# Four row norms at the head of each MLP, taken together on ScalarE: a transformer block on eight cores

## The chip, the cores and the metric

The kernel runs on the 8 cores of one Trainium2 chip, one sequence of a batch of 8 on each, with no traffic between the cores. The metric is the time of one execution in microseconds of device time, of the slowest core. A core has five engines with queues of their own, which meet only at semaphores: TensorE (PE, matmuls and transposes), VectorE (DVE), ScalarE (ACT, functions looked up in tables, which have to be loaded first), GpSimd (POOL) and SyncE (SP, which here only issues DMAs).

## What is computed

Every core takes x (2048 x 1024) through one attention layer and two layers of local attention and MLP. Cut to what matters:

```python
def reference(x, ...):
    x = _layernorm(x + attention(x))            # 16 heads, rope
    y = x
    for l in range(2):
        y = layer(y, ...)
    return _layernorm(x + y)

def layer(x, ...):
    h = shift_token(x)                          # half of the features from the row before
    q, k, v = split(h @ wqkv)
    x = x + local_attention(q, k, v) @ wo       # windows of 512 rows
    h = shift_token(x)
    h = (h - mean(h)) / sqrt(var(h) + 1e-05) * lg + lb
    a, g = split(h @ w1 + b1)                   # 2 x 2730
    return x + (a * gelu(g)) @ w2 + b2
```

## The kernel before

The 2048 tokens are 16 "rows" of 128 tokens; four rows are a window of 512. A hand-written planner, class Plan, sets the order on all engines: it makes a list of steps, and each engine's program walks that list and issues for each step what concerns it. A step has transposes, a unit of attention (qk), jobs for PE (done), values (av), an MLP tile (mlp), a row of the second matmul (w2) and extras (ex). Extras are put ahead by `self.later[step].append(...)`. Within a step, DVE and ScalarE do evictions of jobs first, then the extras, then the eviction of the MLP tile.

Jobs that matter here, with `t` the row: "o" is the output projection of the local attention, in two halves of 4 matmuls (L1196), which DVE adds to the row (L1468) and takes the first half's statistics of (L1471). The row is spilled to DRAM, and its second half is read back shifted by one token (SyncE, L786 and L790). Then come

- "L1": DVE's statistics of the second half (L1376) and their joining to mean and variance, `mv` (L1380), and on ScalarE the roots, `rstd` = exp(-0.5 ln(var + eps)) (L1564, L1566);
- "L2": DVE's norm of the row in two operations (L1394, L1398), into a bf16 row;
- "h": PE's 8 transposes of that row (L1177), which ScalarE copies into the transposed activations XW (L1609).

The first matmul of the MLP (L1229) goes by tiles of 128 hidden features by 512 tokens, 16 matmuls each (8 for the value, 8 for the gate). ScalarE evicts the gate with gelu (L1582), DVE multiplies the value with it (L1337). A window's tiles need the "h" of its four rows. The tiles stand in pairs of PSUM banks, three pairs for the first nine tiles, so tile i needs the evictions of tile i - 3. The first nine tiles are three feature blocks by windows 0 to 2: tiles 0 and 1 stand ahead of the output projections of rows 12 to 15, tiles 2 to 8 between their norms; tiles 9, 10, 11 are window 3, and need row 15's "h". Softmax exponentials are L1520, the logarithms and exponentials that divide a finished chunk are L1550, L1551 and L1553, and DVE copies a chunk from PSUM with L1276 and divides it with L1268 and L1269. gelu and the pair of ln and exp are in different tables; the compiler puts a load (ACT_TABLE_LOAD) wherever the other table is needed, and the profile gives it the line of the function behind it.

Stage 0 rows ("W", the first attention) and stage 3 rows (the last norm) use the same "L1" and "L2" extras.

Of the kernel before, what the change touches and what calls it, by code (L numbers as in the profile page):

```python
# [168 lines left out]
def layer_units(w):  # L169


    if w > 0:
        return LAYER_TILES
    return [LAYER_TILES[0], LAYER_TILES[1], LAYER_TILES[2][:1]]


class Plan:
# [87 lines left out]
    def follow(self, job, now):  # L265

        kind, l, a, b = job
        if kind == "s" and b == 3:
            self.later[now + 1].append(("G1", 0, a))
            self.later[now + 3].append(("G2", 0, a))  # L270
        elif kind == "W" and b == 1:
            self.later[now + 1].append(("L1", 0, a))
            self.lns.append((now + 3, 0, a, "X"))
        elif kind == "o" and b == 1:
            self.later[now + (4 if a < 12 else 3)].append(("L1", l + 1, a))
            self.lns.append((now + (6 if a < 12 else 5), l + 1, a, "h"))
        elif kind in "kq":
            self.later[now + 1].append(("SQ", l, job))
            if kind == "q":
                self.norms.append((now + 2, l, a, b))  # L280
# [94 lines left out]
    def layer(self, l):  # L375
        self.begin.append(self.now())
        self.wide = True
        rows = [j for j in self.queue if j[1][0] == "W"]
        self.queue = [j for j in self.queue if j[1][0] != "W"]
        self.window_jobs(l, 0)  # L380

        for i, j in enumerate(rows):
            self.queue.insert(min(i + i // 2 + 1, len(self.queue)), j)
        for w in range(NW):
            if w + 1 < NW:
                self.window_jobs(l, w + 1)
            rest = LP * len(layer_units(w))
            for c in range(LP):
                n = len(self.chunks)
                self.chunks.append(("l", l, w, c))  # L390
                tiles = layer_units(w)
                for i in range(len(tiles)):
                    while not self.unit_ready(l, w, c):
                        if self.norms and self.norms[0][0] <= self.now():
                            self.norm(8)
                        else:
                            self.step(8)
                    self.wide = False
                    fill = max(4, -(-self.mm_left() // rest))
                    rest -= 1  # L400
                    self.norm(fill // 2)
                    u = len(self.units)
                    self.units.append((n, i, i == 0, i == len(tiles) - 1))
                    self.step(fill, qk=u)
        while self.queue or self.open or self.pend:
            self.step(8)

        first = [(cc, b) for cc in range(3) for b in range(3)]
        for cc, b in first[:2]:
            self.step(mlp=(l, cc, b))  # L410
        for t in range(12, 16):
            for h in range(2):
                self.push("o", l, t, h)
        while self.queue or self.open:
            self.step(8)
        for cc, b in first[2:]:
            self.step(mlp=(l, cc, b))
            if any(ready <= self.now() for ready, _ in self.queue):
                self.step(8)
        while self.later or self.lns or self.queue:  # L420
            self.step(8)
        rest = [(cc, 3) for cc in range(3)] + [(cc, b) for cc in range(3, NHC) for b in range(4)]
        for cc, b in rest:
            self.step(mlp=(l, cc, b))
        for t in range(NT):
            self.step(w2=(l, t))
            if l == 0 and t > 0:
                self.push("Y", l, t - 1, 0)
                self.step(8)
            if l == 1:  # L430
                self.later[self.now()].append(("L1", 3, t))
                self.later[self.now()].append(("L2", 3, t))
        if l == 0:
            self.push("Y", l, NT - 1, 0)
            self.step(8)
        while self.later:
            self.step()
# [36 lines left out]
def build_nc():  # L474
# [67 lines left out]
    with es:  # L542
# [158 lines left out]
        def ln_index(stage, t):  # L701

            return 16 * stage + t
# [777 lines left out]
        def scalar_program(e):  # L1481
# [5 lines left out]
            for st in STEPS:  # L1487
# [5 lines left out]
                if st.qk is not None:  # L1493
                    u = st.qk
                    n, i, first, final = UNITS[u]
                    kind, l, a, b = CHUNKS[n]
# [26 lines left out]
                if st.nk is not None:  # L1523
                    u = st.nk
                    l, w, c = UNITS[u][1]
# [10 lines left out]
                for what, l, job in st.ex:  # L1536
                    if what == "SQ":
                        r = lrope(l, job[2], 2 * job[3] + (job[0] == "q"))
                        if r >= 4:
                            k = r - 4  # L1540
# [14 lines left out]
                for what, a, b in st.ex:  # L1555
                    if what == "G1":
                        e.wait_ge(s.V_g, 6 * b + 5)
                        e.activation(gc, gc, AF.Ln, bias=tiny).then_inc(s.S_gg, gg.up())
                        e.wait_ge(s.S_gg, gg.n)
                        e.activation(gc, gc, AF.Exp, scale=0.5).then_inc(s.S_gg, gg.up())  # L1560
                    elif what == "L1":
                        k = ln_index(a, b)
                        e.wait_ge(s.V_mv, k + 1)
                        e.activation(rstd[b % 4], mv[b % 4][:, 1:2], AF.Ln, bias=eps).then_inc(s.S_own, own.up())  # L1564
                        e.wait_ge(s.S_own, own.n)
                        e.activation(rstd[b % 4], rstd[b % 4], AF.Exp, scale=-0.5).then_inc(s.S_rs, 1)  # L1566
                if st.mlp is not None:
                    l, cc, b = st.mlp
# [15 lines left out]
                if st.w2 is not None and st.w2[0] == 0:  # L1584
                    l, t = st.w2
# [38 lines left out]
        block.tensor(tensor_program)  # L1624
        block.vector(vector_program)
        block.scalar(scalar_program)
    return nc

# [15 lines left out]
```

## Time and profile before

| | us |
|---|---|
| runs of before | 2310.72, 2335.51, 2609.57 (median 2335.51) |
| the profiled execution | 2311.18 |
| its span on the slowest core (core 3) | 2309.6 |
| spans of all cores | 2292.4 to 2309.6 |
| PE busy | 2073.4 (90%) |
| DVE busy | 1144.2 (50%) |
| ScalarE busy | 1137.1 (49%) |
| GpSimd busy | 680.3 (29%) |

The span runs from the first to the last instruction of a core; the execution's own time has 1.6 us more around it. PE is the engine to watch: where it is busy nothing can be won by moving the others, and where it is idle its releaser says who was late. Times in the rows below are us from the start of the span of core 3. Layer 0's MLP begins near 1065, layer 1's near 1823.

### The profile page before, as it was taken

The page shows a single profiled execution, that of the slowest core. Times are in us where ns is not written, and L with a number is a line of the kernel's source. Part 1 is how long each engine was busy: PE and PEld are TensorE (multiplying, and loading weights), DVE is VectorE, ACT ScalarE, POOL GpSimd, SP SyncE. Part 2 cuts the span into 40 slices and gives each one's busy share as a digit, 9 for nine tenths or more (in the row PEclk, how much of TensorE's full clock was granted, in tenths as well). Part 3 has the DMA queues.
Part 4 walks back from the last instruction along what each step waited for, and adds up shares of the span by engine and source line. Part 5 has one row for each costly group of instructions (what it writes and reads, how often), then busy time and mean ns, then how long its engine had stood idle before and what let it go on. Part 6 is the DMA issues. An engine that isn't in the chain of part 4 may idle for free.

```text
span 2309.6 us, 33611 instructions; the slowest of 8 cores (2292.4 to 2309.6 us)
## 1 busy us (share of the span) xinstructions
PE 2073.4 (90%) x10320; PEld 846.5 (37%) x10320; DVE 1144.2 (50%) x1759; ACT 1137.1 (49%) x1348; POOL 680.3 (29%) x558
## 2 busy tenths in 40 slices
PE   5999999999889787887999999997878789999998
PEld 2323222222223333333444444443333344444443
DVE  5565566555746767767322221115677632222455
ACT  2488889888787256775312211225767532211100
POOL 3243243333525564320110002226432011000443
PEclk9999999999999999999899999999999999999999
DMA  8200020300103241243562214322024356221343
GB/s 226 36 10 1 10 41 7 64 10 19 46 19 111 101 138 48 77 120 128 113 111 37 37 19 121 135 95 97 28 88 113 124 124 111 45 37 19 119 169 123
DMA packets 51929, 177.68 MB, mean 77 GB/s; under 512 B 6704, under 2 KB 7088, under 8 KB 49584
## 3 DMA queue, kind: packets, MB, share of 16 engines
q1 hardware_dynamic: 36640, 124.15, 15.4%
q0 software_dynamic: 15120, 51.39, 13.0%
q8 instruction: 93, 1.52, 0.3%
q14 instruction: 76, 0.62, 0.1%
HBM read 184.95 MB, written 41.95 MB: 98 GB/s over the span
## 4 chain that ended last, share of the span: by engine, by line
PE 72%; DVE 10%; issue 7%; ACT 5%; DMA 2%; POOL 2%; SPq 1%; DVEq 0%; ACTq 0%; POOLq 0%
PE PS L1229 24%; PE PS L1244 13%; PE PS L1106 9%; PE PS L1043 6%; PE PS L1149 5%; PE PS L1190 2%; PE PS L1141 2%; PE PS L1162 2%; PE PS L1186 2%; PE PS L1196 2%; PE PS L1118 1%; ACT ARENA L1509 1%; DVE ARENA L1418 1%; DVE ARENA L1417 1%; PE PS L1054 1%
## 5 line engine op out<-in xcount | busy, mean ns | idle before, releaser
L1509 ACT ACTIVATE ARENA<-PS,gbias 128x1024 bf16<-128x1024 f32 x512 | 552.2, 1115 | 95.6 <-PE PS L1044 94.1
L1229 PE MATMUL PS<-ARENA 128*128 128x512 bf16 x2688 | 590.0, 382 | 0.0
L1229 PEld LDWEIGHTS PS<-ARENA 128*128 128x128 bf16 x2688 | 264.7, 99 | 320.7 <-issue 10.4
L1337 DVE SCALAR_TENSOR_TENSOR ARENA<-PS,b_s,ARENA 128x512 bf16<-128x512 f32 x168 | 125.9, 751 | 434.3 <-ACT ARENA L1582 434.1
L1582 ACT ACTIVATE ARENA<-PS,b_s 128x512 f32<-128x512 f32 x168 | 115.2, 687 | 438.5 <-PE PS L1229 438.4
L1106 PE MATMUL PS<-ARENA 128*128 128x512 bf16 x1024 | 306.0, 386 | 8.6 <-ACT ARENA L1509 7.4
L1244 PE MATMUL PS<-ARENA 128*128 128x512 bf16 x1408 | 306.5, 379 | 4.4 <-DVE ARENA L1331 4.4
L1043 PE MATMUL PS<-ARENA 64*128 64x512 bf16 x512 | 199.8, 390 | 13.6 <-ACT ARENA L1509 12.2
L1044 PE MATMUL PS<-ARENA 64*128 64x512 bf16 x512 | 200.5, 392 | 0.0
L1244 PEld LDWEIGHTS PS<-ARENA 128*128 128x128 bf16 x1408 | 137.0, 98 | 167.7 <-issue 5.3
L937 POOL DMA_DIRECT2D ARENA<-l_w x36 | 19.0, 528 | 594.1 <-PE PS L1229 593.2
L1520 ACT ACTIVATE ARENA<-PS,lbias 128x1024 bf16<-128x1024 f32 x144 | 154.7, 1087 | 53.5 <-PE PS L1061 53.4
L879 POOL TENSOR_TENSOR ARENA<-ARENA 128x512 bf16<-128x512 f32 x64 | 83.2, 1300 | 317.5 <-DVE ARENA L1443 317.5
L1149 PE MATMUL PS<-ARENA 128*128 128x512 bf16 x512 | 159.1, 391 | 4.9 <-DVE ARENA L1426 2.3
L1276 DVE COPY ARENA<-PS 128x1024 f32<-128x1024 f32 x64 | 78.3, 1223 | 160.0 <-PE PS L1106 113.6
L1190 PE MATMUL PS<-ARENA 128*128 128x512 bf16 x512 | 132.7, 392 | 20.3 <-DVE ARENA L1418 11.5
L896 POOL TENSOR_TENSOR ARENA<-ARENA 128x512 f32<-128x512 f32 x64 | 87.2, 1362 | 215.7 <-DVE ARENA L1418 214.3
L1343 DVE TENSOR_TENSOR ARENA<-PS,ARENA 128x1024 f32<-128x1024 f32 x32 | 39.2, 1224 | 194.4 <-PE PS L1244 150.8
L1043 PEld LDWEIGHTS PS<-ARENA 64*128 64x128 bf16 x512 | 47.4, 93 | 233.5 <-issue 233.4
L1106 PEld LDWEIGHTS PS<-ARENA 128*128 128x128 bf16 x1024 | 90.6, 98 | 114.4 <-issue 40.9
L1564 ACT ACTIVATE rstd<-mv,eps_s 128x1 f32<-128x1 f32 x64 | 18.8, 294 | 222.7 <-DVE mv L1380 222.5
L1298 DVE RECIPROCAL ARENA<-ARENA 128x128 f32<-128x128 f32 x128 | 111.9, 918 | 2.2
(125 smaller groups left out, 2605.9 us busy)
## 6 DMA issues: line engine op xcount, KB each, us to landing
ARENA<-spill_x SPq DMA_DIRECT2D x80, 512.0 KB, 4.2
spill_x<-ARENA SPq DMA_DIRECT2D x64, 512.0 KB, 2.7
ARENA<-l_w POOLq DMA_DIRECT2D x44, 512.0 KB, 5.2
ARENA<-x SPq DMA_DIRECT2D x32, 512.0 KB, 7.4
ARENA<-l_w POOLq DMA_DIRECT2D x44, 256.0 KB, 8.1
ARENA<-xpos SPq DMA_DIRECT2D x8, 1024.0 KB, 6.8
ARENA<-spill_x SPq DMA_DIRECT2D x32, 256.0 KB, 2.8
out<-ARENA SPq DMA_DIRECT2D x16, 512.0 KB, 2.7
```

The source lines that it names most:

```text
L1043: e.matmul(S[:, 0:512], kt[0:64, i * 128:(i + 1) * 128], q[0:64, :], start=True, stop=True)
L1044: e.matmul(S[:, 512:1024], kt[64:128, i * 128:(i + 1) * 128], q[64:128, :], start=True, stop=True).then_inc(s.T_qk, 1)
L1106: k = e.matmul(bank(4 + h), m.V[a][i][:, 64 * h:64 * h + 128], P[:, h * 512:(h + 1) * 512], start=first, stop=final)
L1149: k = e.matmul(out, m.WQK[a % 2][:, c * 256 + col:c * 256 + col + 128], m.XW[b][:, c, :], start=c == 0, stop=c == 7)
L1190: k = e.matmul(out, m.LQK[:, col:col + 128], m.XW[a][:, c, :], start=c == 0, stop=c == 7)
L1229: k = e.matmul(bank(2 * p + ag), m.W1[cc % 4][:, c * 256 + ag * 128:c * 256 + ag * 128 + 128], m.XW[b][:, c, :], start=c == 0, stop=c == 7)
L1244: k = e.matmul(bank(2 * (t % 3) + h), m.H2[t // 4][cc][:, (t % 4) * 128:(t % 4 + 1) * 128], m.W2[:, cc * D + h * 512:cc * D + (h + 1) * 51 ...
L1298: e.reciprocal(r, r).then_inc(s.V_rc, 1)
L1337: e.scalar_tensor_tensor(m.H2[b][cc], bank(2 * mlp_pair(i)[0]), b1c[:, cc:cc + 1], m.GL[i % 3], ALU.add, ALU.mult).then_inc(s.V_h2, 1)
L1509: e.activation(exps(u), bank(2 * (u % 2), 2), AF.Exp, bias=gbias[a % 2][:, b:b + 1], scale=GSCALE).then_inc(s.S_exp, 1)
L1520: e.activation(exps(u).rearrange("p (h t) -> p h t", h=2)[:, :, 0:width], bank(2 * (u % 2), 2).rearrange("p (h t) -> p h t", h=2)[:, :, 0: ...
L1582: e.activation(m.GL[i % 3], bank(2 * mlp_pair(i)[0] + 1), AF.Gelu, bias=b1c[:, NHC + cc:NHC + cc + 1]).then_inc(s.S_gel, 1)
```

## The change

"L1" is split: it keeps DVE's statistics, and a new extra "LA" is ScalarE's roots. For rows of stages 0 and 3 both stand in the same step, as before. For rows 0 to 11 of each layer "LA" comes one step after "L1". For rows 12 to 15 the extras no longer follow their own projection: behind tiles 2 and 3, all four "L1" come in one step and all four "LA" in the next; then tile 4 with the norm of row 12, tile 5 with the norm of row 13 and the transposes of row 12, and so on, to tile 8 with the transposes of row 15.

```diff
@@ follow
         elif kind == "W" and b == 1:
             self.later[now + 1].append(("L1", 0, a))
+            self.later[now + 1].append(("LA", 0, a))
             self.lns.append((now + 3, 0, a, "X"))
         elif kind == "o" and b == 1:
-            self.later[now + (4 if a < 12 else 3)].append(("L1", l + 1, a))
-            self.lns.append((now + (6 if a < 12 else 5), l + 1, a, "h"))
+            if a < 12:
+                self.later[now + 4].append(("L1", l + 1, a))
+                self.later[now + 5].append(("LA", l + 1, a))
+                self.lns.append((now + 6, l + 1, a, "h"))
@@ layer
         while self.queue or self.open:
             self.step(8)
-        for cc, b in first[2:]:
+        for cc, b in first[2:4]:
             self.step(mlp=(l, cc, b))
-            if any(ready <= self.now() for ready, _ in self.queue):
+        for what in ("L1", "LA"):
+            for t in range(12, 16):
+                self.later[self.now() + (what == "LA")].append((what, l + 1, t))
+        self.step(8)
+        for k, (cc, b) in enumerate(first[4:]):
+            if k < 4:
+                self.later[self.now()].append(("L2", l + 1, 12 + k))
+            self.step(mlp=(l, cc, b))
+            if k > 0:
+                self.push("h", l, 11 + k, 0)
                 self.step(8)
@@ layer, second matmul
             if l == 1:
                 self.later[self.now()].append(("L1", 3, t))
+                self.later[self.now()].append(("LA", 3, t))
                 self.later[self.now()].append(("L2", 3, t))
@@ scalar_program
-                    elif what == "L1":
+                    elif what == "LA":
                         k = ln_index(a, b)
                         e.wait_ge(s.V_mv, k + 1)
```

In the change's orders these lines stand 13 further down than before: ScalarE's gelu is L1595 there and its roots L1577 and L1579, the copy of an "h" L1622, PE's tile matmul L1242, DVE's statistics L1389 and L1393, its norm L1407 and L1411, its product L1350.

ScalarE at the head of layer 0's MLP, before, from the gelus of tiles 0 and 1 (L1582 x2) to that of tile 6; rstd0 to rstd3 are here the roots of rows 12 to 15:

```order
L1582 ACTIVATE ARENA<-PS,b1_s 128x512 x2
L1609 COPY ARENA<-PS 128x8x128
L1564 ACTIVATE rstd0<-mv0,eps_s 128x1
L1566 ACTIVATE rstd0<-rstd0 128x1
L1564 ACTIVATE rstd1<-mv1,eps_s 128x1
L1566 ACTIVATE rstd1<-rstd1 128x1
L1582 ACTIVATE ARENA<-PS,b1_s 128x512
L1564 ACTIVATE rstd2<-mv2,eps_s 128x1
L1566 ACTIVATE rstd2<-rstd2 128x1
L1582 ACTIVATE ARENA<-PS,b1_s 128x512
L1609 COPY ARENA<-PS 128x8x128
L1564 ACTIVATE rstd3<-mv3,eps_s 128x1
```

and the change's, at the same place, with the roots of row 11 and the chunk's three functions ahead of the first tile:

```order
L1563 ACTIVATE ARENA<-ARENA 64x512
L1564 ACTIVATE ARENA<-ARENA 64x512
L1566 ACTIVATE ARENA<-ARENA 128x512
L1577 ACTIVATE rstd3<-mv3,eps_s 128x1
L1579 ACTIVATE rstd3<-rstd3 128x1
L1595 ACTIVATE ARENA<-PS,b1_s 128x512 x2
L1622 COPY ARENA<-PS 128x8x128
L1595 ACTIVATE ARENA<-PS,b1_s 128x512 x2
L1577 ACTIVATE rstd0<-mv0,eps_s 128x1
L1579 ACTIVATE rstd0<-rstd0 128x1
L1577 ACTIVATE rstd1<-mv1,eps_s 128x1
L1579 ACTIVATE rstd1<-rstd1 128x1
```

The gelus of tiles 2 and 3 now stand ahead of all four roots (two more rows' follow), and row 11's roots behind the chunk's functions, where before they stood ahead of row 10's copy and of these.

DVE at the same place, the change's order, from the statistics of row 12 to the product of tile 5:

```order
L1350 SCALAR_TENSOR_TENSOR ARENA<-PS,b1_s,ARENA 128x512 x2
L1389 BN_STATS stats0<-ARENA 128x6
L1393 BN_AGGR mv0<-stats0 128x2
L1389 BN_STATS stats1<-ARENA 128x6
L1393 BN_AGGR mv1<-stats1 128x2
L1389 BN_STATS stats2<-ARENA 128x6
L1393 BN_AGGR mv2<-stats2 128x2
L1389 BN_STATS stats3<-ARENA 128x6
L1393 BN_AGGR mv3<-stats3 128x2
L1407 SCALAR_TENSOR_TENSOR ARENA<-ARENA,mv0 128x1024
L1411 SCALAR_TENSOR_TENSOR ARENA<-ARENA,rstd0 128x1024
L1350 SCALAR_TENSOR_TENSOR ARENA<-PS,b1_s,ARENA 128x512
```

and before, where the products (L1337) and the norm of row 12 stood between the statistics:

```order
L1376 BN_STATS stats1<-ARENA 128x6
L1380 BN_AGGR mv1<-stats1 128x2
L1394 SCALAR_TENSOR_TENSOR ARENA<-ARENA,mv0 128x1024
L1398 SCALAR_TENSOR_TENSOR ARENA<-ARENA,rstd0 128x1024
L1337 SCALAR_TENSOR_TENSOR ARENA<-PS,b1_s,ARENA 128x512
L1376 BN_STATS stats2<-ARENA 128x6
L1380 BN_AGGR mv2<-stats2 128x2
L1337 SCALAR_TENSOR_TENSOR ARENA<-PS,b1_s,ARENA 128x512
L1376 BN_STATS stats3<-ARENA 128x6
L1380 BN_AGGR mv3<-stats3 128x2
L1394 SCALAR_TENSOR_TENSOR ARENA<-ARENA,mv1 128x1024
L1398 SCALAR_TENSOR_TENSOR ARENA<-ARENA,rstd1 128x1024
```

No norm stands before row 15's statistics any more. PE at the same place, as one piece of each order: before, tiles 2 and 3 (x32), then a row's transposes after each tile,

```order
L1196 MATMUL PS<-ARENA 128x512 x24
L1229 MATMUL PS<-ARENA 128x512 x32
L1177 MATMUL PS<-ident_s,ARENA 128x128 x8
L1229 MATMUL PS<-ARENA 128x512 x16
L1177 MATMUL PS<-ident_s,ARENA 128x128 x8
```

and now tiles 2 to 5 (x64) ahead of row 12's transposes, and none left between row 15's and tile 9:

```order
L1209 MATMUL PS<-ARENA 128x512 x24
L1242 MATMUL PS<-ARENA 128x512 x64
L1190 MATMUL PS<-ident_s,ARENA 128x128 x8
L1242 MATMUL PS<-ARENA 128x512 x16
L1190 MATMUL PS<-ident_s,ARENA 128x128 x8
```

Two tiles moved from behind the transposes to ahead of them. The orders of GpSimd and SyncE are the same in both kernels.

## Rows read from the trace of the kernel before

**Rows 1.** The page's chain that ended last, shares of the span by engine.
```profile
PE 72%; DVE 10%; issue 7%; ACT 5%; DMA 2%; POOL 2%; SPq 1%; DVEq 0%; ACTq 0%; POOLq 0%
```
**Rows 2.** Groups of ScalarE: count, busy us, mean ns, idle before.
```profile
L1582 ACT ACT_TABLE_LOAD x8 | 10.3, 1283 | 0.1
...
L1564 ACT ACT_TABLE_LOAD x7 | 9.0, 1283 | 41.7 <-DVE mv L1380 41.7
```
**Rows 3.** Chain of waits in order of time: start us, us, what.
```profile
1119.24 265.91 PE PS L1229 x1232
```
**Rows 4.** PE's timeline, layer 0: start us, us, what [idle before <-releaser].
```profile
1065.25 7.07 PE L1229 MATMUL PS<-ARENA 128*128 128x512 bf16 x32
...
1077.32 0.61 PE L1177 MATMUL PS<-ident_s,ARENA 128*128 128x128 bf16 x8 [2.81 <-DVE ARENA L1468]
1078.81 5.30 PE L1196 MATMUL PS<-ARENA 128*128 128x512 bf16 x16 [0.89 <-DVE ARENA L1468]
...
1086.77 7.07 PE L1229 MATMUL PS<-ARENA 128*128 128x512 bf16 x32
1097.67 1.01 PE L1177 MATMUL PS<-ident_s,ARENA 128*128 128x128 bf16 x8 [3.84 <-DVE ARENA L1398]
1098.48 6.06 PE L1229 MATMUL PS<-ARENA 128*128 128x512 bf16 x16
1108.13 1.01 PE L1177 MATMUL PS<-ident_s,ARENA 128*128 128x128 bf16 x8 [3.59 <-DVE ARENA L1398]
...
1119.07 41.17 PE L1229 MATMUL PS<-ARENA 128*128 128x512 bf16 x190
```
**Rows 5.** PE's timeline, layer 1.
```profile
1844.39 7.07 PE L1229 MATMUL PS<-ARENA 128*128 128x512 bf16 x32
...
1874.32 15.92 PE L1229 MATMUL PS<-ARENA 128*128 128x512 bf16 x73
```
**Rows 6.** ScalarE's timeline, layer 0.
```profile
1067.37 0.29 ACT L1564 ACTIVATE rstd<-mv,eps_s 128x1 f32<-128x1 f32 x1 [3.21 <-DVE mv L1380]
...
1099.42 1.28 ACT L1564 ACT_TABLE_LOAD   x1 [1.98 <-DVE mv L1380]
1100.72 0.29 ACT L1564 ACTIVATE rstd<-mv,eps_s 128x1 f32<-128x1 f32 x1
...
1102.62 0.69 ACT L1582 ACTIVATE ARENA<-PS,b_s 128x512 f32<-128x512 f32 x1
...
1106.58 0.29 ACT L1564 ACTIVATE rstd<-mv,eps_s 128x1 f32<-128x1 f32 x1
```
**Rows 7.** DVE's timeline, layer 0.
```profile
1070.99 0.68 DVE L1268 TENSOR_TENSOR ARENA<-ARENA 64x512 bf16<-64x512 f32 x1 [3.72 <-ACT ARENA L1553]
...
1105.24 1.29 DVE L1394 SCALAR_TENSOR_TENSOR ARENA<-ARENA,mv 128x1024 f32<-128x1024 f32 x1
1106.70 1.28 DVE L1398 SCALAR_TENSOR_TENSOR ARENA<-ARENA,rstd 128x1024 bf16<-128x1024 f32 x1 [0.17 <-DVE ARENA L1394]
```
**Rows 8.** A stretch: us, busy (x) of PE, PEld, DVE, ACT, POOL, PEclk, DMA, GB/s.
```profile
1098.00:1104.00 6.00, 6.00 (x22) 2.55 (x20) 1.69 (x4) 4.45 (x6) 0.00 (x0) 0.55 0.65 225
```
**Rows 9.** SyncE's timeline: the issue of row 15's shifted read.
```profile
1099.12 0.32 SPq L790 DMA_DIRECT2D ARENA<-spill_x  x1
```
**Rows 10.** DMA issues, us to landing: row 13's shifted read, then row 15's.
```profile
ARENA<-spill_x SPq DMA_DIRECT2D x1, 256.0 KB, 5.5
...
ARENA<-spill_x SPq DMA_DIRECT2D x1, 256.0 KB, 2.4
```
**Rows 11.** ScalarE's timeline, window 3: row 8's roots.
```profile
1042.87 0.29 ACT L1564 ACTIVATE rstd<-mv,eps_s 128x1 f32<-128x1 f32 x1 [2.66 <-DVE mv L1380]
```
**Rows 12.** PE's timeline, window 3.
```profile
1044.71 0.40 PE L1054 MATMUL PS<-ARENA 64*128 64x256 bf16 x4 [3.13 <-ACT ARENA L1520]
```
**Rows 13.** Waits in layer 0's windows, 840 to 1066: total us, times, longest.
```profile
PE PS L1054 <- ACT ARENA L1520: 5.9, 4, 3.1
...
DVE ARENA L1394 <- ACT rstd L1566: 3.1, 3, 1.3
```

## The prediction

> **What bounds the kernel now.** I read the chain of waits first [rows 1]. It is on PE for 72% of the span, with 7% of issue time. The reader is to see there that only PE time or PE idle time pays. The change touches PE's work nowhere, so its worth is the idle time of PE, and its time at the lower clock, at the places where ScalarE's roots stand in the way. A search for those places in PE's timeline finds the head of each MLP [rows 4]: in layer 0, tiles 2 and 3 (x32) start at 1086.77, and PE then waits 3.84 us and 3.59 us for row norms on DVE (L1398) before it comes into its steady run at 1119.07. A full-speed matmul of the MLP costs 265.91/1232 = 0.216 us [rows 3]. From 1086.77 to 1119.07 stand 80 matmuls (17.3 us) and four rows of transposes at 0.44 us from their start to the next start, 19.1 us in all; the trace shows 32.3 us, so 13.2 us are lost. In layer 1 the same work goes from 1844.39 to 1874.32 [rows 5]: 29.9 us, 10.8 us lost. Together 24.0 us, about 1% of the kernel: this is the whole prize of that place.
>
> Why it is lost: ScalarE alternates. Behind the wait for row 14's statistics it loads a table (1.28 us), takes the two roots, loads the other table, and only then evicts tile 3 at 1102.62 [rows 6]. DVE multiplies that tile, takes row 15's statistics, and only then may the next roots begin; the norm of row 13, whose roots were taken long before, starts at 1105.24 behind all that [rows 7]. So one turn of ScalarE and DVE costs 5.86 us (row 14's roots at 1100.72, row 15's at 1106.58), and DVE's norms stand behind such turns. And after the idle time the clock is at a mean of 0.55, that is nearly all at the 1.2 GHz level in place of 2.4 [rows 8]: tile 4 (x16) took 6.06 us [rows 4] where 3.45 is full speed.
>
> **The change, part by part.** *Tables.* The kernel has 15 loads behind these two functions [rows 2]. In each MLP the orders show gelu, roots 12 and 13, gelu, roots 14, gelu, roots 15, gelu: 7 loads; afterwards gelu, four roots, gelu: 3. Eight loads go, 8 x 1.283 = 10.3 us of ScalarE. That isn't the gain, as PE waits for the turn and not for the load. The row on the load shows it ending at 1100.70 and the root starting at 1100.72 [rows 6]. The Trainium skill ("ScalarE: Activation LUTs", What ACT_TABLE_LOAD costs) states 1283 ns of load and about 1380 ns of drain for each switch; the load agrees with the trace, the drain doesn't, and an estimate by that page would be 8 x 2.66 = 21 us in place of 10.3.
>
> *Tiles 2 to 5, layer 0, from 1086.77.* They now stand together (x64): 64 x 0.216 = 13.8, PE is done at 1100.6. Their evictions no longer stand behind roots, each follows its tile, and the banks that tile 5 needs are those of tile 2, free at about 1092. The statistics of rows 12 to 14 are taken on DVE from 1095.5 on, behind tile 3's product. Row 15's second half is what comes last: its read is issued at 1099.12 [rows 9] and needs 2.4 us [rows 10], so the statistics run 1101.6 to 1102.6 (0.68, 0.17, 0.21). The change adds nothing to that chain of transfers, and the queue of SyncE stands as before. Behind the statistics of row 15 are queued on DVE the norm of row 12 (1.28 + 0.17 + 1.28 = 2.75 us by rows 7) and the products of tiles 4 and 5, and on ScalarE the evictions of tiles 4 and 5. Row 12's norm is done at 1105.5, its transposes start, and PE has been idle 4.8 us: one wait in place of the two. I take tile 6 at the low clock as tile 4 had it, 6.06 us, then h13, tile 7, h14, tile 8 and h15, at 0.44 and 3.45 us: the norms of rows 13 to 15 come at 1108.9, 1112.3 and 1116.4, ahead of PE each time. Tile 8 ends and h15 is transposed at 1120.4. Tile 9 needs the copy of row 15, which before had tiles 7 and 8 to hide behind and now has nothing: ScalarE's 1.0 us and the hand-over, 1.3 us. Tile 9 starts at 1121.8. Before, it started two tiles after 1119.07, at 1126.0. **Gain 4.2 us.** In layer 1 the same count, with a read that lands 0.3 us later and 3.6 us of idle time, gives 1877.3 against 1881.2, 3.9 us. Taken: 4 each, **8 us**. Bounds: nothing, if the read of row 15 takes the 5.5 us of row 13's read [rows 10] and the idle time grows by 3.1, with one more tile at the low clock (2.6); and 6.6 each if the clock stays up.
>
> *Row 11's roots.* Rows 0 to 11 get their roots one step after their statistics. For row 11 this puts them behind the last chunk's logarithms. Now ScalarE waits 3.21 us for row 11's statistics at 1067.37 [rows 6], with row 10's copy and the chunk's three activations behind it, and DVE waits 3.72 us for these at 1070.99 [rows 7]. The copy's transposes are done when tile 0 starts at 1065.25 [rows 4], and DVE has copied the chunk's values ahead of row 11's statistics, which are there at 1067.3 and take 1.06 (0.68, 0.17, 0.21), so by 1066.3. The copy and the three activations (3.0 us in all, from 1067.9 to 1070.9 today) can end near 1068.4, and DVE goes on at 1068.5 instead of 1070.99. What is late next is the product of tile 1, whose matmuls end at 1072.3 [rows 4]: DVE gets through it at 1073.9 instead of 1076.4. Behind it stand the eviction of row 12, PE's 2.81 us of idle time at 1077.32, and the whole chain of spills [rows 4]. Taken: **2.5 us** a layer, 5 in all. Bounds: 0 (a transfer ends last anyway) and 4.4, when the 16 matmuls at 1078.81, which took 5.30 us [rows 4] for 3.45, keep the full clock.
>
> *Rows 8 to 10, in window 3.* ScalarE waits 2.66 us for row 8's statistics with a softmax exponential behind it [rows 11], and PE stands 3.13 us for that exponential [rows 12]. The exponential now goes first. ScalarE is free for it from 1040.2 (1042.87 less 2.66), so PE goes on at 1041.4 instead of 1044.7, and loses 0.8 of this again at the next exponential, which now stands behind the root: up to 2.4 us, and about 1 for each of rows 9 and 10. DVE's own order isn't touched and gives the pace for part of it: nearest to what the evictions of rows and chunks leave free, I take **1.5 us** a layer, 3 in all; bounds 0 and 4.4.
>
> *Rows 0 to 7.* PE waits 5.9 us in a layer's windows for exponentials, DVE 3.1 us for roots [rows 13]. Roots that stand one step later can cost DVE up to 1.1 us (an exponential) in each row, and save PE some of its 5.9. Most of PE's idle time there is released by DVE's L1418 and not by ScalarE. Taken 0, bounds +3 and -2 a layer. The rows of stages 0 and 3 keep their order: nothing.
>
> **Sum.** 8 + 5 + 3 = 16 us. The profiled execution took 2311.2 us with a span of 2309.6, so 2311.2 - 16 = **2295**. The three runs of before are 2310.7, 2335.5 and 2609.6, and their median is 24 us above this execution: about 1% of spread that the change hasn't made.
>
> **The rivals.**
> (a) *Only the tiles pay, or not even they.* The read of row 15 comes late, or DVE gives the pace in the windows. For it: 5.51 us for row 13's read, and DVE is released by other transfers too. 2311.2 - 8 = 2303 to 2311.
> (b) *The whole loss goes.* If the idle time before h12 is short, the clock stays up and the alternation was all of the loss, then it is 24.0 - 2.6 (the bare copy of row 15, twice), and with it the 8 us of row 11 and window 3 and half of what their upper bounds hold beyond these (17.6 - 8 = 9.6): 24.0 - 2.6 + 8 + 4.8 = 34, so 2277. Against it: row 15's read, which no order of ScalarE brings forward. The skill's rule (same page, Table sets: the hidden batching unit) to do all of one set before switching speaks for this case, and the trace agrees as far as the two sets do alternate here with 1.283 us each.
> (c) *Slower: later roots hold up DVE.* Each of the 24 rows 0 to 11 has its roots behind one exponential (1.1 us) more, DVE can't pass its norm, and PE waits for DVE's evictions at most places of a window. Price 24 x 1.1 = 26 us; with the tiles' 8 and row 11's 5 back, 2311.2 + 13 = 2324. It decides from the point where DVE's waits for roots grow from 3.1 to over 11 us a layer. Against it: three of the ten rows only make DVE wait today, each by about 1 us.
> (d) *It doesn't do what it says.* Loads would stay 15, if the gelus of tiles 4 or 5 fell between the roots. The order of ScalarE excludes it.
>
> **How the numbers follow.** The forecast, 2283 to 2303, has 0.50; (a) 0.25; (b) 0.12; (c) 0.13. The range reaches from (b)'s 2277 to (c)'s 2324, widened at the top to 2332 because a median of few runs can lie 1% above the profiled one: **2276 to 2332**. About 2% is what a measurement of this kernel can tell from no change; 2% faster would be below 2265 (against the profiled execution), outside all cases, 2% slower above 2357, likewise: faster 0.05, same 0.92, slower 0.03.
>
> **What the profile after would show.** Right: the loads of these two functions fall from 15 to 7; tiles 2 to 5 without a gap; one idle time of 4 to 7 us before row 12's transposes, released by DVE's norm, and DVE before it by a transfer or by row 15's statistics; the next tile at the low clock; 1.3 us for ScalarE's copy before tile 9; the steady run of each MLP starting some 4 us sooner counted from tile 2; the wait at row 11's roots gone and DVE's 3.72 with it. Wrong: the idle time of PE above 8 us, DVE's waits for roots in the windows above 10 us a layer, or the windows as long as before.

## The result, and the profile after

The change is a little faster: the ratio of its time to the kernel's before is 0.9947, 95% interval 0.9929 to 0.9965. Its median is 2299.9 us, and its profiled execution took 2300.4 (span 2298.9, core 2) against 2311.2. The chip has a slower state, in which the cores of one die or of both show a lower granted clock, and executions in it, such as the 2609.57 of before, count in none of the ratios and medians here and below. The 2335.51 of before isn't typical either: the median of before is 2309 to 2311 us in every comparison, and only beside e5 to e8 do two more times of that size come, 2330.74 and 2336.84. So 0.53% is 12 us. That is clear of noise, though far below the 2% that the prediction took for the least that can be told from no change.

The chain that ended last [rows 1] has hardly moved, and the table loads of the two functions [rows 2] fell from 15 to 7:

```profile
PE 71%; DVE 10%; issue 7%; ACT 5%; DMA 3%; POOL 2%; SPq 1%; DVEq 0%; ACTq 0%; POOLq 0%
```
```profile
L1595 ACT ACT_TABLE_LOAD x4 | 5.1, 1283 | 3.5 <-PE PS L1242 3.5
L1577 ACT ACT_TABLE_LOAD x3 | 3.8, 1283 | 20.2 <-DVE mv L1393 20.2
```

PE's timeline at the head of layer 0's MLP (start us, us, what, idle before), which answers to [rows 4]:

```profile
1065.34 1.01 PE L1190 MATMUL PS<-ident_s,ARENA 128*128 128x128 bf16 x8 [1.34 <-DVE ARENA L1411]
1066.15 8.37 PE L1242 MATMUL PS<-ARENA 128*128 128x512 bf16 x32
1074.36 1.89 PE L1209 MATMUL PS<-ARENA 128*128 128x512 bf16 x7
1077.08 0.61 PE L1190 MATMUL PS<-ident_s,ARENA 128*128 128x128 bf16 x8 [0.83 <-DVE ARENA L1481]
...
1085.36 13.98 PE L1242 MATMUL PS<-ARENA 128*128 128x512 bf16 x63
1104.01 1.01 PE L1190 MATMUL PS<-ident_s,ARENA 128*128 128x128 bf16 x8 [4.67 <-DVE ARENA L1411]
1105.24 5.63 PE L1242 MATMUL PS<-ARENA 128*128 128x512 bf16 x15 [0.22 <-issue]
```

Tiles 2 to 5 stand in one block without a gap, then there is one wait of 4.67 us for row 12's norm, and tile 6 runs for the most part at the low clock: 5.63 us for the 15 matmuls recorded. The stretch behind it shows the clock (busy of PE, PEld, DVE, ACT, POOL, then PEclk), as [rows 8] did:

```profile
1104.00:1110.00 6.00, 5.78 (x20) 2.73 (x22) 5.66 (x6) 1.36 (x2) 0.00 (x0) 0.52 0.20 81
```

Two waits of 3.84 and 3.59 us have become one of 4.67. What ends it is in DVE's timeline [rows 7]:

```profile
1096.90 0.21 DVE L1393 BATCH_NORM_AGGREGATE mv<-stats 128x2 f32<-128x12 f32 x1 [0.17 <-DVE stats L1389]
1100.01 0.69 DVE L1389 BATCH_NORM_STATS2 stats<-ARENA 128x6 f32<-128x512 f32 x1 [2.91 <-DMA ARENA<-spill_x]
1100.88 0.21 DVE L1393 BATCH_NORM_AGGREGATE mv<-stats 128x2 f32<-128x12 f32 x1 [0.17 <-DVE stats L1389]
1101.12 1.28 DVE L1407 SCALAR_TENSOR_TENSOR ARENA<-ARENA,mv 128x1024 f32<-128x1024 f32 x1
```

DVE has three rows' statistics at 1097.1, and their roots are taken by 1098.1 on ScalarE (timeline of core 2), but the norm of row 12 stands behind row 15's statistics, and these wait 2.91 us for row 15's shifted read. The chain of waits shows where this read comes from: three spills, each issued only when the one before has landed, since the shifted read that stands between them on SyncE (L803) waits for that landing:

```profile
1081.92 5.65 DMA spill_x<-ARENA
1087.63 0.32 SPq L803
1087.95 0.05 issue
1088.04 3.92 DMA spill_x<-ARENA
1092.03 0.32 SPq L803
1092.34 0.05 issue
1092.43 4.75 DMA spill_x<-ARENA
1097.25 2.67 DMA ARENA<-spill_x
1100.01 0.70 DVE stats L1389
```

Ahead of the MLP the roots are late enough now. Row 11's no longer wait for anything (ScalarE's timeline, against [rows 6], where they waited 3.21 us), and row 8's wait 1.59 instead of 2.66 [rows 11], with three exponentials in front of them:

```profile
1039.96 3.17 ACT L1533 ACTIVATE ARENA<-PS,lbias 128x1024 bf16<-128x1024 f32 x3
1044.73 0.29 ACT L1577 ACTIVATE rstd<-mv,eps_s 128x1 f32<-128x1 f32 x1 [1.59 <-DVE mv L1393]
...
1068.85 0.63 ACT L1566 ACTIVATE ARENA<-ARENA 128x512 f32<-128x512 f32 x1
1069.39 0.28 ACT L1577 ACTIVATE rstd<-mv,eps_s 128x1 f32<-128x1 f32 x1
```

One execution of one core is a poor ruler for gains of 1 to 3 us. So I cut each profiled execution at marks that every core has, the first weight loads on PE of: a layer, row 8's output projection, tile 0, row 12's projection, tile 2, tile 9. The table has the median of the eight cores, in us, for layer 0 / layer 1; the names at its head are those of the kernels below.

```
                      before       change        e1           e2           e3           e5
layer to row 8     261.9/228.2  258.6/226.2  261.3/228.1  257.0/223.8  262.9/228.0  259.2/226.2
row 8 to tile 0     37.5/37.9    34.8/35.6    38.6/37.9    35.6/35.8    38.2/36.9    36.8/36.6
tile 0 to row 12     7.4/7.4      8.1/8.8      7.9/7.4      8.1/6.7      6.7/6.7      7.4/7.4
row 12 to tile 2    13.9/13.9    11.0/11.0    12.8/13.9    11.0/11.1    11.1/11.1    13.9/13.9
tile 2 to tile 9    36.2/36.5    35.4/35.1    34.4/34.5    37.9/37.5    37.3/37.3    35.8/36.2

                       e4           e6           e7           e8           e9          e10
layer to row 8     256.9/225.2  258.4/225.8  258.2/226.1  260.5/228.9  257.3/222.2  261.5/227.0
row 8 to tile 0     35.4/35.5    34.8/34.9    35.6/35.6    39.3/39.0    35.0/35.2    35.4/35.4
tile 0 to row 12     8.1/7.5      8.1/8.4      8.2/8.4      8.9/9.1      7.9/7.4      7.9/8.2
row 12 to tile 2    11.0/11.0    11.0/11.1    11.0/11.0    11.0/11.0    11.0/11.6    12.5/12.5
tile 2 to tile 9    30.0/29.7    29.7/29.7    30.0/29.7    30.0/30.0    27.9/27.9    36.3/36.1
```

These are medians of one execution each. The windows are programmed alike in several of these kernels, and that shows the scatter: the windows take 261.3 to 262.9 us in layer 0 and 228.0 to 228.2 in layer 1 where the roots are early (before, e1, e3), and 256.9 to 259.2 and 222.2 to 226.2 where they are late (the change, e2, e4, e5, e6, e7, e9).

By this table the change takes 5.3 us off the windows (3.3 and 2.0), 5.0 between row 8 and tile 0, 3.7 between tile 0 and tile 2, and 2.2 from tile 2 to tile 9, where the four roots were put together: 16.2 in all. Outside these stretches it lost 5.5: 2.6 ahead of layer 0, 3.3 in the two second matmuls, less 0.4 behind tile 9. The change issues nothing else there, and other kernels below, which share those stretches with it, have them short again.

### The profile page after: what moved, and what is told of

It is laid out like the page before. It is cut to its first block, busy times and chain, and to the rows that moved or that the text cites. A ratio compares the mean times of both kernels' runs of the same rounds, so it can differ in the third digit from the quotient of the medians.

```text
span 2298.9 us, 33402 instructions; the slowest of 8 cores (2281.3 to 2298.9 us)
## 1 busy us (share of the span) xinstructions
PE 2064.6 (90%) x10119; PEld 849.7 (37%) x10320; DVE 1134.9 (49%) x1759; ACT 1124.9 (49%) x1340; POOL 679.1 (30%) x558
## 4 chain that ended last, share of the span: by engine, by line
PE 71%; DVE 10%; issue 7%; ACT 5%; DMA 3%; POOL 2%; SPq 1%; DVEq 0%; ACTq 0%; POOLq 0%
PE PS L1242 24%; PE PS L1257 13%; PE PS L1119 8%; PE PS L1056 6%; PE PS L1162 5%; PE PS L1154 2%; PE PS L1175 2%; PE PS L1203 2%; PE PS L1199 2%; PE PS L1209 1%; PE PS L1131 1%; DMA spill_x<-ARENA 1%; ACT ARENA L1522 1%; DMA ARENA<-x 1%; DVE ARENA L1431 1%
## 5 line engine op out<-in xcount | busy, mean ns | idle before, releaser
L1242 PE MATMUL PS<-ARENA 128*128 128x512 bf16 x2634 | 586.4, 382 | 6.1 <-DVE ARENA L1350 3.1
L1242 PEld LDWEIGHTS PS<-ARENA 128*128 128x128 bf16 x2688 | 264.6, 99 | 324.0 <-issue 13.7
L1595 ACT ACTIVATE ARENA<-PS,b_s 128x512 f32<-128x512 f32 x168 | 115.2, 687 | 465.0 <-PE PS L1242 464.9
L1350 DVE SCALAR_TENSOR_TENSOR ARENA<-PS,b_s,ARENA 128x512 bf16<-128x512 f32 x168 | 126.1, 750 | 429.6 <-ACT ARENA L1595 429.4
L1119 PE MATMUL PS<-ARENA 128*128 128x512 bf16 x1002 | 302.9, 387 | 13.1 <-ACT ARENA L1522 8.1
L1257 PE MATMUL PS<-ARENA 128*128 128x512 bf16 x1379 | 306.1, 382 | 5.9 <-DVE ARENA L1344 4.4
L1056 PE MATMUL PS<-ARENA 64*128 64x512 bf16 x512 | 200.5, 392 | 13.7 <-ACT ARENA L1522 11.3
L1162 PE MATMUL PS<-ARENA 128*128 128x512 bf16 x490 | 152.9, 391 | 5.8 <-DVE ARENA L1439 2.2
L1203 PE MATMUL PS<-ARENA 128*128 128x512 bf16 x496 | 131.2, 396 | 22.5 <-DVE ARENA L1431 14.7
L1356 DVE TENSOR_TENSOR ARENA<-PS,ARENA 128x1024 f32<-128x1024 f32 x32 | 39.2, 1225 | 206.8 <-PE PS L1257 189.4
L1577 ACT ACTIVATE rstd<-mv,eps_s 128x1 f32<-128x1 f32 x64 | 18.6, 291 | 188.5 <-DVE mv L1393 188.4
```

The source lines that it names most:

```text
L1056: e.matmul(S[:, 0:512], kt[0:64, i * 128:(i + 1) * 128], q[0:64, :], start=True, stop=True)
L1119: k = e.matmul(bank(4 + h), m.V[a][i][:, 64 * h:64 * h + 128], P[:, h * 512:(h + 1) * 512], start=first, stop=final)
L1162: k = e.matmul(out, m.WQK[a % 2][:, c * 256 + col:c * 256 + col + 128], m.XW[b][:, c, :], start=c == 0, stop=c == 7)
L1203: k = e.matmul(out, m.LQK[:, col:col + 128], m.XW[a][:, c, :], start=c == 0, stop=c == 7)
L1242: k = e.matmul(bank(2 * p + ag), m.W1[cc % 4][:, c * 256 + ag * 128:c * 256 + ag * 128 + 128], m.XW[b][:, c, :], start=c == 0, stop=c == 7)
L1257: k = e.matmul(bank(2 * (t % 3) + h), m.H2[t // 4][cc][:, (t % 4) * 128:(t % 4 + 1) * 128], m.W2[:, cc * D + h * 512:cc * D + (h + 1) * 51 ...
```

## The experiments

The diffs show the lines that matter. In e2, e3, e5 and e10 the extras "LA" of stages 0 and 3 stand as in the change, and are left out here.

Theory L, formed from this table: the gain comes from the roots of rows 0 to 11, one step later; the four roots together give little. Its rival, theory B, was the forecast's main term: the four roots together pay.

**e1_batch_only**, the four rows together and nothing else (against the change):

```diff
-                self.later[now + 5].append(("LA", l + 1, a))
+                self.later[now + 4].append(("LA", l + 1, a))
```

> Rows 12 to 15 as in the change, but the roots of rows 0 to 11 in the same step as their statistics, as before. Theory L (most of the gain comes from the roots that stand one step later): windows 0 to 2 take what they took before (261.9 and 228.2 us in the two layers, median of the cores), from row 8's projection to tile 0 37.5 and 37.9, from row 12's projection to tile 2 13.9, and only the stretch from tile 2 to tile 9 is the change's, 35.4 and 35.1 against 36.2 and 36.5; some 2 us faster in all, ratio 0.999. Theory B (the four roots together pay, and the rest is scatter): all stretches as in the change, ratio 0.995.

Measured: ratio 1.0002, 0.9988 to 1.0016. The stretch from tile 2 to tile 9 got 1.8 and 2.0 us shorter, nothing else did beyond the scatter. Neither these 3.8 us nor the eight table loads less (10.3 us of ScalarE) show as a gain in the whole time.

**e2_late_only**, the kernel before with the roots of rows 0 to 11 one step later:

```diff
             self.later[now + (4 if a < 12 else 3)].append(("L1", l + 1, a))
+            self.later[now + (5 if a < 12 else 3)].append(("LA", l + 1, a))
```

> Rows 0 to 11 as in the change (roots one step later), rows 12 to 15 as before, with all their table loads (15). Theory L: stretches up to tile 2 as in the change (windows 258.6 and 226.2, row 8 to tile 0 34.8 and 35.6, row 12 to tile 2 11.0), tile 2 to tile 9 as before, 36.2 and 36.5, so about 10 us faster than before, ratio 0.9955. Theory B: no faster than before, ratio 1.000.

Measured: 0.9941, 0.9918 to 0.9963, as much as the whole change. Theory L holds for the whole time. It missed one detail: from tile 2 to tile 9 it takes 1.7 and 1.0 us more than before. PE gets to tile 2 sooner and the transfers of row 15 don't follow as far: its shifted read is issued 12.3 us behind tile 2 in both layers, where it was 10.7 and 10.6 before (medians of the cores). Some of what was won ahead is given back there.

**e3_row11_only**, the same line with 5 for row 11 alone and 4 for rows 0 to 10.

> Only row 11's roots stand one step later in each layer, all else as before. If my term for row 11 is right, the stretch from row 12's projection to tile 2 falls from 13.9 to 11.0 and the rest stays: 2.5 to 3 us a layer, ratio 0.9975. If that stretch is short in the change because PE's clock or the windows ahead of it are another, it stays at 13.9, ratio 1.000.

Measured: 0.9991, 0.9974 to 1.0009. Row 12 to tile 2 fell from 13.9 to 11.1 in both layers, and tile 0 to row 12 by 0.7; but tile 2 to tile 9 rose by 1.1 and 0.8. So the term for row 11 is real at its place, about 2.5 us net a layer by the stretches, while the whole time doesn't show it beyond its noise.

**e5_rows0to7**, 5 for rows 0 to 7 alone.

> Only the roots of rows 0 to 7 stand one step later in each layer, rows 8 to 15 as before. The change and the run with all twelve rows later took 3.3 to 4.9 and 2.0 to 4.4 us off the windows 0 to 2 (from the layer's start to row 8's projection). If rows 0 to 7 do this by themselves, the windows fall by the same 4 to 5 us a layer and the rest stays: ratio 0.996. If the gain is that of my term for rows 0 to 7 (none), the windows stay at 261.9 and 228.2: ratio 1.000.

Measured: 0.9951, 0.9920 to 0.9982. Here the two high times of before enter the ratio; by the medians, 2303.3 against 2310.1 us, it is 0.9971. The windows fell by 2.7 and 2.0 us, row 8 to tile 0 by 0.7 and 1.3, and hardly anything behind: 6.7 us in all, which goes with the 6.8 between the medians. The rows to which the prediction gave nothing pay by themselves.

Why they do: the prediction had looked for exponentials behind the roots. The waits of PE in layer 0's windows (total us, times, longest) show another function of ScalarE well above them, the squares (L1543) for the norms of q and k; before on core 3, then the change on core 2:

```profile
PE PS L1082 <- ACT ARENA L1543: 14.4, 6, 4.5
```
```profile
PE PS L1095 <- ACT ARENA L1556: 5.6, 3, 4.5
...
PE PS L1096 <- ACT ARENA L1556: 3.6, 2, 2.0
```

The longest of them, 4.5 us, stands in both: it lies behind roots of stage 0, whose order is unchanged. Summed in this way and averaged over the cores, PE's waits for squares are 14.6 and 12.5 us in the two layers before, 11.3 and 10.3 in the change, and its waits for exponentials rise from 1.4 and 1.4 to 2.0 and 2.0. **e10_squares_behind** puts this to the test: all twelve rows' roots a step later, behind that step's exponential, but ahead of its squares, and with that also ahead of its copies and of a finished chunk's three functions.

```diff
+                for what, a, b in st.ex:
+                    if what == "LA" and a in (1, 2) and b < 12:
+                        roots(a, b)
                 for what, l, job in st.ex:
                     if what == "SQ":
```

> All twelve rows' roots one step later, but on ScalarE ahead of that step's squares (L1543 of before) and behind its exponential only; rows 12 to 15 as before. In the windows 0 to 2, PE's waits for these squares fell from 14.6 to 11.8 us and from 12.5 to 10.4 with all roots later, its waits for exponentials didn't fall. If the squares behind the roots are the reason, the windows go back to about 261 and 228 and the run keeps only what follows row 8: ratio 0.998. If the exponentials are, they stay at 257 and 224: ratio 0.994.

Measured: 0.9971, 0.9961 to 0.9981. In layer 0 the windows are back among those with early roots (261.5), in layer 1 they stand between the two kinds (227.0). Row 8 to tile 0 stays won (35.4 and 35.4), row 12 to tile 2 about half (12.5 and 12.5). PE's waits for squares are 13.5 and 11.6 us, where e2 has 11.8 and 10.4: more than half of what e2 took off them is back. So the squares are a part of the windows' gain. They aren't all of it (2.8 us of 4.9 in layer 0 between before and e2), and the table doesn't show that e10's longer windows come from them alone.

Another part is in the same view. PE also waits for ScalarE's copies (L1604 and L1609 of before), 4.5 and 6.9 us in the windows of the two layers before, 2.4 and 4.4 in e2. Squares and copies together, less the 0.6 us more for exponentials, are 4.3 and 4.0 us, near the windows' 4.9 and 4.4. In e10 the copies' waits stay low (2.3 and 4.9). No run tests the copies by themselves.

**e4_row15_apart** takes up the wait at the head of the MLP. Row 15 leaves the batch, at the price of two table loads more in each MLP:

```diff
-            for t in range(12, 16):
+            for t in range(12, 15):
                 self.later[self.now() + (what == "LA")].append((what, l + 1, t))
...
+            if k == 1:
+                self.later[self.now()].append(("L1", l + 1, 15))
+                self.later[self.now() + 1].append(("LA", l + 1, 15))
```

> The change with row 15 taken apart: statistics and roots of rows 12 to 14 together behind tile 3, row 15's statistics behind the product of tile 4 and its roots behind row 12's copy; two table loads more in each MLP (11 behind the two functions in place of 7). Theory D (the batch waits for row 15's shifted read, and all norms wait with it): PE's idle time before row 12's transposes falls from 4.7 us to under 2, tile 6 runs at the full clock, and tile 2 to tile 9 takes about 29 to 31 us in place of 35.4 and 35.1: some 9 to 12 us faster than the change. Theory T (table loads are what costs): four more loads, no faster or 1 to 5 us slower than the change.

Measured: 2284.4 and 2286.4 us, too few for a ratio; the median of before beside them was 2309.2. The stretch went from 35.4 and 35.1 to 30.0 and 29.7. PE's timeline in layer 0:

```profile
1080.32 13.98 PE L1245 MATMUL PS<-ARENA 128*128 128x512 bf16 x64
1095.65 0.61 PE L1193 MATMUL PS<-ident_s,ARENA 128*128 128x128 bf16 x8 [1.36 <-DVE ARENA L1414]
1096.09 3.62 PE L1245 MATMUL PS<-ARENA 128*128 128x512 bf16 x16
```

1.36 us of waiting in place of 4.67, and behind it tile 6 at full speed, 3.62 in place of 5.63 for one matmul less: theory D holds, and the four more table loads (11 against 7) cost nothing that shows.

**e6_spills_ahead** leaves all four rows together and mends the transfers instead: row 15's residual is loaded first, and each spill is issued ahead of the read of the row before.

```diff
+                if w == 3:
+                    e.wait_ge(s.V_ln, ln_index(l + 1, 11) + 1)
+                    ...
+                    e.dma_start(out=m.XR[3], in_=src[15 * 128:16 * 128, :]).then_inc(D_xr[3], 16)
+                    spill(12)
+                    for t in (13, 14, 15):
+                        spill(t)
+                        shifted(t - 1)
+                    shifted(15)
+                    continue
```

> The change with another order on SyncE for rows 12 to 15 of each layer: row 15's residual is loaded as soon as row 11 is normed, and each row's spill is issued ahead of the shifted read of the row before it. Theory D (the batch waits for row 15's read at the end of a chain of spill, landing, read): row 15's statistics come 2 to 4 us sooner after tile 2 (11 to 13 us in place of 15), PE's idle time before row 12's transposes shrinks by as much, tile 2 to tile 9 takes 31 to 33 us in place of 35.4 and 35.1: 4 to 8 us faster than the change. If the transfers are bound by the DMA engines and not by the chain, statistics stay at 15 us and the time at the change's.

Measured: 0.9899, 0.9864 to 0.9934. The stretch is 29.7 in both layers, and DVE's timeline in layer 0 has no transfer to wait for any more:

```profile
1090.35 0.68 DVE L1407 BATCH_NORM_STATS2 stats<-ARENA 128x6 f32<-128x512 f32 x1
...
1093.26 0.67 DVE L1407 BATCH_NORM_STATS2 stats<-ARENA 128x6 f32<-128x512 f32 x1
1094.10 0.21 DVE L1411 BATCH_NORM_AGGREGATE mv<-stats 128x2 f32<-128x12 f32 x1 [0.17 <-DVE stats L1407]
1094.34 1.28 DVE L1425 SCALAR_TENSOR_TENSOR ARENA<-ARENA,mv 128x1024 f32<-128x1024 f32 x1
```

Two ways that share nothing but the cause, the read of row 15, give about the same, 5.4 to 5.7 us a layer. It was the order of the transfers that made the read late, not what the DMA engines can move.

**e7_apart_spills**, both at once.

> Row 15 apart (two table loads more in each MLP) and the same order of SyncE. Row 15's read is no longer waited for in either, so what can still be won is the read of row 14 and PE's 1.4 us before row 12's transposes: tile 2 to tile 9 at 29 to 30 us, 0 to 2 us faster than row 15 apart alone. If the table loads cost more than the wait for the read, the order of SyncE with all four rows together would be the faster of the two.

Measured: 0.9894, 0.9856 to 0.9931, the stretch at 30.0 and 29.7. Nothing is added, as expected, since each alone removes the same wait.

**e8_norm_later**, e4 with the norm of rows 0 to 11 one step later as well (`now + 7` for `now + 6`).

> Row 15 apart, and for rows 0 to 11 the norm too one step later than in the change (seven steps behind the projection, roots five). In the change DVE waits 5.8 us for roots in the windows of layer 0 and the clock of tiles 0 and 1 falls behind row 10's late norm. If these waits cost PE, the windows get 1 to 3 us shorter a layer; if the later norm holds up the rows' buffers and the loads behind them, they get longer.

Measured: 0.9938, 0.9906 to 0.997, and its median is 12 us above e4's. The windows are 3.6 and 3.7 us longer than e4's, row 8 to tile 0 by 3.9 and 3.5. The traced execution took 2308.1 us, 10 more than that median, and in layer 0 the windows of two of its cores took 271 and 273 us; the median of the other six is 260.3, still 3.4 above e4's. Later was better for the roots by one step; for the norm it is worse. DVE no longer waits for roots in the windows (4.5 and 4.1 us in e4), but PE's waits for squares grow from 10.7 and 10.4 us to 20.5 and 18.7. Why the squares come later was not tested.

**e9_two_ahead**, e6 with the statistics of rows 12 and 13 ahead of tile 3's product.

> The change with the other order on SyncE (spills ahead of reads), and DVE's statistics of rows 12 and 13 ahead of the product of tile 3 in place of behind it. With the transfers early, DVE's four statistics and row 12's norm behind that product are what row 12's transposes wait for (1.65 us of PE). Two of them ahead take 1.9 us out of that queue: tile 2 to tile 9 falls from 29.7 to 28.1, 3 us faster in all. If row 13's or 12's read isn't there yet, the product of tile 3 waits for it and the stretch stays.

Measured: 0.9875, 0.9846 to 0.9903, median 2280.4 us against 2309.8 of before: the fastest version, some 19 us below the change. The stretch is 27.9 in both layers, a little better than expected, and PE has only one wait left in it, before tile 9:

```profile
1080.14 13.98 PE L1263 MATMUL PS<-ARENA 128*128 128x512 bf16 x64
1094.21 0.61 PE L1211 MATMUL PS<-ident_s,ARENA 128*128 128x128 bf16 x8
...
1105.90 0.61 PE L1211 MATMUL PS<-ident_s,ARENA 128*128 128x128 bf16 x8
1108.06 7.28 PE L1263 MATMUL PS<-ARENA 128*128 128x512 bf16 x33 [1.54 <-DVE ARENA L1371]
```

## Why the prediction was wrong, and where it was right

*The number.* The forecast time, 2295, lies 5 us from the 2300 measured, but it stood for another gain. The sum was 16 us, 0.7%, against the profiled execution; the median of the runs shown was 24 us higher, so 2295 read as 1.7% against that median. Measured is 0.53%, 12 us. The stretches of the table add up to 16.2, beside a sum of 16, but that is luck: the main term of 8 came out at 2.2, the windows, put at nothing, gave 5.3, and 5.5 were lost outside. The prediction called those 24 us a spread that the change hadn't made, and yet let its number stand as a bare 2295; the later runs of before, with medians of 2309 to 2311, bear out the profiled execution as the base and not the median.

*Tiles 2 to 9, the sum's main term, 4 us a layer.* This is the step that failed. Measured are 0.8 and 1.4 us in the change, 1.8 and 2.0 alone (e1). The working of layer 0 holds: row 12's transposes were put 18.7 us behind tile 2 and came at 18.7 (median of the cores), tile 9 was put at 35.0 and came at 35.4. What was mis-sized is what it was compared with. The stretch of before was read from core 3 alone, at 39.2 us in layer 0, and the eight cores take 33.7 to 39.2 with a median of 36.2. In layer 1 core 3 is near the median (36.8), but there the new wait was put too short: the transposes came at 19.1 and not about 17.5. The read of row 15, counted from tile 2, was issued later than before (11.8 against 10.6 us) when PE came to tile 2 sooner. The prediction had named this read as what comes last, and kept its time from the old chain. Its sum for layer 1 is off as well: with 3.6 us of idle time its own terms put tile 9 at 1877.8 and not 1877.3. The copy of row 15 ahead of tile 9 was put at 1.3 us, and PE's wait there is 1.54 on core 2.

*Row 11's roots, 2.5 us a layer.* Right at its place: the wait of 3.21 us is gone and row 12 to tile 2 lost 2.9 us. DVE's 3.72 us before the chunk's division didn't go, as the prediction had said, but fell to 2.28:

```profile
1069.59 0.68 DVE L1281 TENSOR_TENSOR ARENA<-ARENA 64x512 bf16<-64x512 f32 x1 [2.28 <-ACT ARENA L1566]
```

Tile 0 to row 12 took 0.7 and 1.4 more in the change: PE waits 1.34 us for row 10's norm just before tile 0, and tiles 0 and 1 then took 8.37 us in place of 7.07, at a granted clock of 0.65 between 1066 and 1070. That cost was not in the sum.

*Rows 8 to 10, 1.5 us a layer.* Measured 2.7 and 2.3 between row 8 and tile 0, inside the bounds. But e5, in which rows 8 to 11 stand as before, already has 0.7 and 1.3 of this, so some 2.0 and 1.0 are left for these rows, near the 1.5 that was put.

*Rows 0 to 7, nothing, bounds +3 and -2.* Measured 3.3 and 2.0 in the change, 2.7 and 2.0 alone (e5). The prediction looked only at the exponentials as the work that stands behind the roots, and missed the squares, which were PE's largest wait for ScalarE in the windows, and the copies.

*The rivals.* Case (a), only the tiles pay, is false in the way it was put: the tiles alone don't pay (e1), and all else does (e2). Case (b), the whole loss of the alternation gone, is false for the change, but not for the place: with the transfers reordered too, e9 brings the stretch from 36.2 to 27.9, 8.3 us a layer. Case (c), slower, didn't come: DVE's waits for roots in the windows rose from 2.2 and 1.8 us to 4.5 and 4.1 (means of the cores), far from the 11 from which it was to decide, and the later roots save PE more than that. The rule to finish one table set before switching (the Trainium skill, "ScalarE: Activation LUTs", Table sets: the hidden batching unit) was followed by the change for these four rows. The trace doesn't bear it out as a gain here: e1 shows nothing that can be measured in the whole time, as the batch waits for its last member, and e4, which switches to the roots' table and back once more in each MLP, is some 13 to 15 us faster than the change.

## What to carry to other kernels

Taking small operations together saves table loads, but the batch isn't done before its slowest input is there, and everything queued behind it on both engines waits for that input: look at when the last member's data arrives before you join them, and either leave it out or bring it forward. In an engine that works in program order, ask of every short operation that waits what stands directly behind it, all kinds of it, and not only the kind that you expect. Take the "before" of a stretch as the median of all cores, since a single core's can be off by more than the gain.

## What the runs showed that I had not expected

The clock follows even short idle times unevenly. After a wait of 4.67 us tile 6 runs at a granted clock of 0.52, which is the 1.2 GHz level, and after 1.36 us in e4 it stays at full speed (1.00); but tiles 0 and 1 of the change, behind two waits of 1.85 and 1.34 us, lost 1.3 us to it. The 1.34 us stand in the rows of PE after, the other wait just ahead of them:

```profile
1063.41 0.60 PE L1131 MATMUL PS<-ARENA 128*128 128x384 bf16 x4 [1.85 <-ACT ARENA L1533]
```

At the start of the second matmul the same wait of 2.26 us stands in both kernels, and the 88 matmuls behind it took 19.15 us before and 20.84 (87 recorded) in the change, where the granted clock was 0.58 in the first 4 us against 1.00:

```profile
1394.31 19.15 PE L1244 MATMUL PS<-ARENA 128*128 128x512 bf16 x88 [2.26 <-DVE ARENA L1331]
```
```profile
1388.98 20.84 PE L1257 MATMUL PS<-ARENA 128*128 128x512 bf16 x87 [2.26 <-DVE ARENA L1344]
```

The 3.3 us that the change lost in its second matmuls are of this size, 1.7 and 1.6. In the change and in e7 the second matmul of layer 0 takes either about 162.4 or about 164.1 us on the single cores, and that of layer 1 either about 160.3 or about 162. What decides between the two isn't shown.
